# B rows of a state-space scan from memory broadcasts instead of TensorE spreads, and the output stored inside the last expert layer

## The chip, the cores and the metric

One core of a Trainium2 chip runs the whole program. The metric is the device time of one execution in microseconds, median of three runs; lower is better.

## The reference

The network has four layers on x of 16 images, 128 channels, 16 x 16 pixels in f32 (4096 tokens). Each layer is a mixer and then a mixture of experts (top 2 of 8), both added to x. The change touches the mixer of layer 1, a state-space scan, and the end of the last experts stage.

```
xz = norm(x) @ in_proj.T ;  xin, z = split(xz)            # 256 channels each
xc = silu(conv4(xin) + b)
dt, B, C = split(xc @ x_proj.T)                            # 8, 16 and 16 columns
dt = softplus(dt @ dt_proj.T + bias) ;  A = -exp(A_log)
h_t = exp(dt_t * A) * h_(t-1) + (dt_t * x_t) * B_t         # 16 states for each channel, restarted per image
y_t = sum over the 16 states of h_t * C_t ;  + xc * D ;  * silu(z) ;  @ out_proj.T
...
out = x + experts(layer 3)                                 # the last addition, then stored as [image, channel, pixel]
```

## The kernel before, in words

Everything is f32 and the image set stays in SBUF as 128 partitions x 4096 columns. The program is a row of stages; each is a block in which every engine has its own instruction list written by hand, with semaphores between them, and a stage starts when all engines have left the one before. SP (the queue that issues plain DMAs) works strictly in order.

**The inputs of the scan** (`state_space_inputs`, L620 to L791). TensorE projects, VectorE convolves, TensorE computes the 8 + 16 + 16 columns, and VectorE evacuates them (L767). SP writes the 32 rows of B and C to memory (`core.bc`, L663). VectorE then splits the 16 rows of B into three bf16 parts whose sum is B: three casts (L774) and two subtractions (L778, the first of which waits for the write to memory because it overwrites B), and SP stacks the parts as 48 rows (`m.bs`, L667). Beside this TensorE computes the time steps in two halves (L707), ScalarE evacuates them (L733), and the softplus follows as VectorE L784, ScalarE L738 (Exp) and L742 (Ln), VectorE L790 and L791. In VectorE's list the split stands ahead of L784. GpSimd fills `m.pick`, 0/1 matrices that pick one state out of the 48 rows.

**The scan** (`state_space_scan`, L794 to L1024). There are 8 chunks of 512 tokens (two images) and 16 states, so 128 steps. One step handles 2 halves x 512 = 1024 columns on 128 partitions:

- ScalarE writes the decay exp(dt * a) into PSUM (L924).
- The input is (dt * x) * B. Row B must stand on all 128 partitions. In three steps of four VectorE multiplies (L950): `m.dtx` from SBUF with a B row that TensorE has spread into PSUM with `pick` (L874). In every fourth step GpSimd multiplies (`make_input`, L1001), with a B row that a DMA has broadcast from memory into the one buffer `b_row` (L849).
- VectorE scans (L962): decay from PSUM, input from SBUF, state into one of four SBUF buffers.
- GpSimd multiplies the state by row C (`weigh`, L1011); row C comes by a broadcast DMA into one of four buffers (L844). Both inputs and the output lie in SBUF.
- TensorE sums the products over the states in PSUM (L888), three steps behind in its list (`LAG`). At step 2 of the next chunk VectorE reads that sum (`finish`, L980 and L984).

VectorE's list is: product of step n+1, scan of step n. A scan needs that GpSimd has weighed the state of four steps earlier.

**Experts and store.** At the end of an experts stage SP loads the results of the experts back from memory, 8 loads of 512 KB (L1294), and VectorE adds them to x in 4 groups of 16 instructions (L1961). Layers 0, 2 and 3 do this, layer 1 doesn't. After layer 3 comes a stage `store` (L2126): 32 transposes on TensorE (L2134), 8 evacuations on ScalarE (L2140), 4 stores of 4 images (L2149).

Of the kernel before, what the change touches and what calls it, by code (L numbers as in the profile page):

```python
# [23 lines left out]
P = 128  # L24
# [595 lines left out]
def state_space_inputs(nc, core, w, m):  # L620
# [3 lines left out]
    with stage(nc, core, "ssin", "in_w", "w_in", "cleared", "proj", "proj_out", "conved", "silu", "xproj", "xproj_out", "split",  # L624
               "stacked", "bc_out", "dt_mm", "dt_v", "dt_abs", "dt_exp", "dt_ln", "a_exp", "chain") as (s, buf):
# [8 lines left out]
        room = m.dtx[:, :, :].rearrange("p h t -> p (h t)").bitcast(BF16)  # L634
        parts = [room[:, q * T:(q + 1) * T] for q in range(3)]
# [12 lines left out]
        with nc.Block(no_gpsimd_drain=True) as block:  # L648
            @block.sync
            def _(sp):  # L650
                zero_last(core, sp)
                sp.dma_start(in_w[:, :], w["L1_in_wT"]).then_inc(s["in_w"], 16)
                sp.dma_start(dt_w[:, :], w["L1_dt_wT"]).then_inc(s["w_in"], 16)
                sp.dma_start(vecs[:, :, :], w["L1_vecs"]).then_inc(s["w_in"], 16)
                sp.dma_start(m.a[:, :, :], w["L1_A_log"]).then_inc(s["w_in"], 16)
                sp.dma_start(m.d[:, :], w["L1_D"]).then_inc(s["w_in"], 16)
                sp.dma_start(m.out_w[:, :, :], w["L1_out_wT"]).then_inc(s["w_in"], 16)
                sp.wait_ge(s["cleared"], 2)
                for at, lo, n in ((0, 0, DTR), (64, DTR, NS), (96, DTR + NS, NS)):
                    sp.dma_start(x_w[:, :, at:at + n], w["L1_x_wT"][:, :, lo:lo + n]).then_inc(s["w_in"], 16)  # L660
                sp.wait_ge(s["xproj_out"], NB)
                for q in range(2):
                    sp.dma_start(core.bc[q * NS:(q + 1) * NS, :], xd[64 + 32 * q:64 + 32 * q + NS, :]).then_inc(s["bc_out"], 16)  # L663
                sp.wait_ge(s["bc_out"], 32)
                sp.wait_ge(s["split"], 3)
                for q in range(3):
                    sp.dma_start(m.bs[q * NS:(q + 1) * NS, :], parts[q][64:64 + NS, :]).then_inc(s["stacked"], 16)  # L667
                sp.wait_ge(s["stacked"], 48)

            @block.gpsimd  # L670
            def _(pool):
                pool.memset(x_w[:, :, :], 0.0).then_inc(s["cleared"], 1)
                pool.memset(xin[:, :, :, 0:LEAD], 0.0).then_inc(s["cleared"], 1)

                pool.memset(m.pick[:, :, :], 0.0).then_inc(s["cleared"], 1)
                for q in range(3):
                    pool.wait_ge(s["cleared"], 3 + q)
                    pool.affine_select(out=m.pick[:, :, :], in_=m.pick[:, :, :], compare_op=ALU.not_equal, fill=1.0,
                                       base=-NS * q, pattern=[[-1, NS], [0, P]], channel_multiplier=1)\
                        .then_inc(s["cleared"], 1)  # L680
                pool.wait_ge(s["cleared"], 6)
# [71 lines left out]
            def _(dve):  # L753
# [18 lines left out]
                rest = xd[64:64 + NS, :]  # L772
                for q in range(3):
                    chain(dve.tensor_copy(parts[q][64:64 + NS, :], rest))  # L774
                    if q == 0:
                        dve.wait_ge(s["bc_out"], 32)
                    if q < 2:
                        chain(dve.tensor_tensor(rest, rest, parts[q][64:64 + NS, :], ALU.subtract))  # L778
                dve.sem_inc(s["split"], 3)
                for h in range(HALVES):  # L780
                    if h == 1:
                        dve.wait_ge(s["stacked"], 48)
# [11 lines left out]
def state_space_scan(nc, core, m):  # L794

    EVERY, DEEP, LAG, FINISH = 4, 4, 3, 2
    Q = P // 2
    BY_DVE = NS - NS // EVERY
    with stage(nc, core, "scan", "b_bc", "cleared", "skip", "decay", "input", "input_p", "h", "hc", "summed", "y_read",
               *(f"c_in{q}" for q in range(DEEP)), "b_in") as (s, buf):  # L800
# [10 lines left out]
        b_row = buf("b", [P, BANK])  # L811
# [11 lines left out]
        b_bc, y_ps = [bank(4), bank(5)], [bank(6), bank(7)]  # L823
# [12 lines left out]
        with nc.Block(no_gpsimd_drain=True) as block:  # L836
            @block.sync
            def _(sp):
# [7 lines left out]
                def load_b(c, n):  # L846
                    if c is not first or n >= EVERY:
                        sp.wait_ge(s["input_p"], pool_step(c, n))
                    sp.dma_start(b_row[:, :], core.bc[n, chunk(c)].partition_broadcast(P)).then_inc(s["b_in"], 16)  # L849

                def loads(c):
                    for n in range(NS):
                        if n % EVERY == 0:
                            load_b(c, n + EVERY - 1)
                        load_c(c, n)
# [7 lines left out]
                sp.wait_ge(s["b_in"], NB * NS // EVERY * 16)  # L863

            @block.tensor
            def _(pe):
                def spread(c, n):

                    if by_pool(n):
                        return  # L870
                    d = dve_step(c, n)
                    if d >= 2:
                        pe.wait_ge(s["input"], d - 1)
                    pe.matmul(b_bc[(n - n // EVERY) % 2], m.pick[:, n, :], m.bs[:, chunk(c)], start=True, stop=True)\  # L874
                        .then_inc(s["b_bc"], 1)

                def spreads(c, n):
                    if n == 0:
                        spread(c, 0)
                    if n < NS - 1:  # L880
                        spread(c, n + 1)

# [23 lines left out]
                for c in range(NB):  # L906
                    for n in range(NS):
                        spreads(c, n)
                        if n >= LAG:
                            add_up(c, n - LAG)  # L910
                        elif c:
                            add_up(c - 1, n + NS - LAG)
                for n in range(NS - LAG, NS):
                    add_up(NB - 1, n)
# [25 lines left out]
            def _(dve):  # L940
                def product(c, n):
                    if by_pool(n):
                        return
                    d = dve_step(c, n)
                    dve.wait_ge(s["b_bc"], d + 1)
# [4 lines left out]
                    dve.tensor_tensor(inp[n % 3], m.dtx[:, :, chunk(c)], over(b_bc[(n - n // EVERY) % 2], 1, HALVES), ALU.mult)\  # L950
# [45 lines left out]
            def _(pool):  # L996
                def make_input(c, n):

                    pool.wait_ge(s["b_in"], pool_step(c, n) * 16 + 16)
                    wait_turn(pool, s["h"], c * NS + n - 2, core.passed)  # L1000
                    pool.tensor_tensor(inp[n % 3], m.dtx[:, :, chunk(c)], over(b_row[:, :], 1, HALVES), ALU.mult)\  # L1001
# [25 lines left out]
def state_space(nc, core, w, m):  # L1027

    with ExitStack() as ctx:
# [4 lines left out]
        m.bs = buf("bs", [3 * NS, T], BF16)  # L1034
        m.pick = buf("pick", [3 * NS, NS, P], BF16)
# [95 lines left out]
def experts(nc, core, layer, w, act_fn, score, n_tiles, capacity=None, bias=True, shared=None,  # L1131
            meanwhile=None, mixed=None, scanned=None, add_after=True):
# [13 lines left out]
    with stage(nc, core, f"ex{layer}", "gate_in", "stats", "var", "std", "normed", "turned_in", "cm", "gated", "shifted", "exped",  # L1146
               "masked", "ranked", "placed", "totals", "copied", "routed", "rows", "made", "summed", "chain", "w_all", *(f"x_in{v}" for v in range(TURN)), "turned", "ready", "h", "act", "y", "y_read",
               "b_in0", "b_in1", "b_in2", "b_in3", "sh_in", "sh_h", "sh_act", "sh_y", "sh_sum",
               "stats_m", "var_m", "std_m", "scaled", "normed_m", "turned_m", "cm_m", "prod", "prod_added", "taken",
# [97 lines left out]
        with nc.Block() as block:  # L1247
            @block.sync
            def _(sp):
# [49 lines left out]
            def _(pe):  # L1299
# [207 lines left out]
                with pe.Fori(0, n_turns) as k:  # L1507
# [6 lines left out]
                    down(k, TURN - 1)  # L1514

            @block.scalar
            def _(act):
# [608 lines left out]
def store(nc, core, out):  # L2126

    with stage(nc, core, "out", "turned", "copied", "stored") as (s, buf):
        y = buf("y", [P, B, HW])
        with nc.Block(no_gpsimd_drain=True) as block:  # L2130
            @block.tensor
            def _(pe):
                for j in range(J):
                    pe.transpose(core.ps[:, j * P:(j + 1) * P], core.x_tm[:, j, :], core.ident[:, :]).then_inc(s["turned"], 1)  # L2134

            @block.scalar
            def _(act):
                for c in turns(act, NB, 4):
                    wait_turn(act, s["turned"], c * 4 + 4, core.passed)
                    act.activation(y[:, bass.ds(c * 2, 2), :], core.ps[:, bass.ds(c * BANK, BANK)]  # L2140
                                   .rearrange("p (b n) -> p b n", b=2), ACT.Copy).then_inc(s["copied"], 1)

            @block.sync
            def _(sp):
                zero_last(core, sp)
                view = out.rearrange("b c n -> c b n")
                for q in range(4):
                    sp.wait_ge(s["copied"], 2 * q + 2)
                    sp.dma_start(view[:, 4 * q:4 * q + 4, :], y[:, 4 * q:4 * q + 4, :]).then_inc(s["stored"], 16)  # L2149
                sp.wait_ge(s["stored"], 64)  # L2150


def metaformer(nc, w, out):
    with ExitStack() as ctx:
# [35 lines left out]
        with nc.sbuf_tensor("ss_gate", [P, HALVES, T], F32) as m.gate, nc.sbuf_tensor("ss_out_w", [P, HALVES, C], F32) as m.out_w:  # L2190
            state_space(nc, core, w, m)
            with nc.sbuf_tensor("wfin", [C, C], F32) as core.wfin:
# [9 lines left out]
                ACT.Gelu, "prob", TILES, shared=w["L3_shared"])  # L2202
        store(nc, core, out)
# [68 lines left out]
```

## Time and profile before

| what | us |
|---|---|
| median of 3 runs (2009.25 to 2016.25) | 2012.88 |
| the profiled execution's own time | 2016.96 |
| its span, first to last instruction | 2015.2 |
| VectorE / GpSimd / TensorE / ScalarE busy in the span | 1257.0 / 946.8 / 1383.2 / 780.9 |

The profile is of one execution. "Busy" is the time that an engine's records cover. Records of consecutive instructions of one engine overlap a little, so the distance from one start to the next is what an instruction costs when the engine never stops. A record also contains the time in which the instruction has started and is held. DVE is VectorE, ACT ScalarE, POOL GpSimd, PE TensorE, SPq the queue of SP.

### The profile page before, as it was taken

The numbers are of one execution on the slowest core, as the hardware profiler recorded it, in microseconds if no ns is written. First come the engines' busy times: TensorE is split into PE (matmuls) and PEld (weight loads), VectorE is DVE, ScalarE is ACT, GpSimd is POOL, SyncE is SP. The second block draws the span as 40 slices with busy tenths as digits, with TensorE's granted clock in tenths as the row PEclk, the third lists the DMA queues.
The fourth block names the chain that finished last, engine by engine and source line by source line (L and its number), as shares of the span: only waits on it lengthen the run. The fifth ranks groups of instructions, "written<-read, shape, count | busy, mean of one in ns | idle before, by whom it ended". The sixth has DMA issues, their size and how long they took to land. (4 is left out here: it accounts for less than half of the span.)

```text
span 2015.2 us, 33996 instructions
## 1 busy us (share of the span) xinstructions
PE 1383.2 (69%) x8944; PEld 1006.5 (50%) x8945; DVE 1257.0 (62%) x2846; ACT 780.9 (39%) x1818; POOL 946.8 (47%) x797
## 2 busy tenths in 40 slices
PE   4699648893383656666665329744799466999992
PEld 2488537892231111111114329733699335899992
DVE  5499873235777999999995652268333485512334
ACT  2399423341255444444442314322233134543441
POOL 1100067652100899999991664507475201733551
PEclk7599758996685676666666559955799767999996
DMA  3800213223000444434442102151222303111224
GB/s 134 334 3 1 94 41 85 80 64 93 10 10 8 114 103 102 103 102 103 104 104 97 42 22 63 48 170 51 64 86 61 99 1 124 53 48 44 67 63 125
DMA packets 131468, 157.26 MB, mean 78 GB/s; under 512 B 19658, under 2 KB 96047, under 8 KB 130784
## 3 DMA queue, kind: packets, MB, share of 16 engines
q1 hardware_dynamic: 113968, 125.57, 22.3%
q0 software_dynamic: 17408, 30.60, 4.6%
q8 instruction: 40, 0.66, 0.1%
q14 instruction: 52, 0.43, 0.1%
HBM read 101.30 MB, written 59.64 MB: 80 GB/s over the span
## 5 line engine op out<-in xcount | busy, mean ns | idle before, releaser
L1989 POOL DMA_INDIRECT results<-ex_y,ex_x x288 | 290.4, 1008 | 276.5 <-DVE ex_y L1951 173.2
L1982 POOL DMA_INDIRECT slots<-ex_row,ex_idx x256 | 255.4, 998 | 233.8 <-DVE ex_idx L1728 131.0
L888 PE MATMUL ps<-xn_cm,ident 64*64 64x512 f32 x1024 | 213.2, 918 | 112.7 <-POOL xn_cm L1011 112.6
L1499 PEld LDWEIGHTS ps<-ex_w_all,ex_hid 128*128 128x128 f32 x2304 | 278.5, 192 | 7.0 <-issue 0.6
L1499 PE MATMUL ps<-ex_w_all,ex_hid 128*128 x2304 | 280.7, 275 | 0.1
L1488 PE MATMUL ps<-ex_xT,ex_w 128*128 128x256 f32 x1152 | 279.1, 386 | 0.7 <-DVE ex_xT L1937 0.7
L1642 ACT ACTIVATE ex_hid<-ps,ex_w_all 128x256 f32<-128x256 f32 x416 | 174.3, 470 | 253.6 <-PE ps L1488 252.1
L924 ACT ACTIVATE ps<-ss_dt_room,ss_a 128x510 f32 (+1 forms) x256 | 166.0, 680 | 235.9 <-DVE xn_cm L962 138.6
L1488 PEld LDWEIGHTS ps<-ex_xT,ex_w 128*128 128x128 f32 x1152 | 212.5, 195 | 24.5 <-DVE ex_xT L1937 1.1
L1011 POOL TENSOR_TENSOR xn_cm<-xn_cm,xn_tm 128x1024 f32<-128x1024 f32 x64 | 150.4, 2350 | 130.1 <-DVE xn_cm L962 130.1
L1951 DVE TENSOR_TENSOR ex_y<-ps,ex_w_all 128x256 f32<-128x256 f32 x104 | 44.2, 425 | 195.4 <-PE ps L1499 195.4
L1011 POOL TENSOR_TENSOR xn_cm<-scan_h,xn_tm 128x1024 f32<-128x1024 f32 x64 | 149.2, 2352 | 15.3 <-PE ps L888 15.3
L888 PEld LDWEIGHTS ps<-xn_cm,ident 64*64 64x64 f32 x1024 | 36.0, 179 | 215.2 <-POOL xn_cm L1011 204.3
L1935 DVE COPY ex_w<-ex_w_all 128x512 f32 x152 | 66.5, 438 | 115.8 <-PE ps L1488 77.8
L508 ACT ACTIVATE inv_diag<-inv_ones_at,inv_tap 128x64 f32<-128x64 f32 x480 | 116.9, 336 | 12.7 <-PE ps L548 8.3
L548 PE MATMUL ps<-inv_pad,inv_diag 64*64 64x256 f32 x1920 | 112.8, 390 | 9.1 <-ACT inv_diag L508 5.7
L594 DVE SCALAR_TENSOR_TENSOR inv_acc<-inv_pad,inv_tap,inv_acc 128x256 f32<-128x256 f32 x288 | 115.0, 480 | 0.0
L962 DVE TENSOR_TENSOR_SCAN xn_cm<-ps,xn_tm 128x1024 f32<-128x1024 f32 x48 | 109.5, 2282 | 0.0
L548 PEld LDWEIGHTS ps<-inv_pad,inv_diag 64*64 64x64 f32 x1920 | 97.4, 135 | 22.5 <-issue 11.9
L243 PE MATMUL ps<-ident,xn_tm 128*128 128x128 f32 x96 | 25.7, 459 | 109.6 <-DVE xn_tm L227 109.6
L1308 PE MATMUL ps<-ident,ex_row 128*128 128x128 f32 x128 | 34.5, 438 | 92.5 <-DVE ex_row L1668 92.4
L1642 ACT ACTIVATE ex_hid<-ps 128x256 f32<-128x256 f32 x160 | 52.7, 381 | 101.9 <-PE ps L1488 101.9
(390 smaller groups left out, 2301.2 us busy)
## 6 DMA issues: line engine op xcount, KB each, us to landing
xn_tm<-bc SPq DMA_DIRECT2D x128, 256.0 KB, 3.5
ex_x<-slots SPq DMA_DIRECT2D x152, 129.0 KB, 2.2
slots<-fill SPq DMA_DIRECT2D x18, 924.5 KB, 16.1
ex_row<-results SPq DMA_DIRECT2D x32, 512.0 KB, 7.2
ex_w_all<-in_L_experts SPq DMA_DIRECT2D x24, 578.0 KB, 8.1
scan_b<-bc SPq DMA_DIRECT2D x32, 256.0 KB, 3.6
results<-ex_y,ex_x POOLq DMA_INDIRECT x288, 2.3
results<-fill SPq DMA_DIRECT2D x4, 1024.0 KB, 24.8
```

The costliest lines, as they stand in the source:

```text
L508: act.activation(diag[n % DIAGS][:, :], ones_at[:, :], ACT.Copy, scale=tap[u][:, k:k + 1])\
L548: last = pe.matmul(prod(u, way)[o:o + Q, :].rearrange(square, y=SIDE), d[r:r + Q, :], window(u, k)[r:r + Q], start=m == 0, stop=m == pairs ...
L594: dve.scalar_tensor_tensor(acc[u][:, :, :], window(u, k), tap[u][:, k:k + 1], acc[u][:, :, :], ALU.mult, ALU.add).then_inc(s["v_done"], 1)
L888: last = pe.matmul(y_ps[h][o:o + Q, :], core.ident[r:r + Q, r:r + Q], rows[r:r + Q, h, :], start=False, stop=stop)
L924: last = act.activation(decay[u][:, h, :, 1:HW], src[:, :, 1:HW], ACT.Exp, scale=m.a[:, h, n:n + 1])
L962: dve.tensor_tensor_scan(h_st[n % DEEP].rearrange("p h n -> p (h n)"), decay[n % 2].rearrange("p h b n -> p (h b n)"), inp[n % 3].rearrang ...
L1011: pool.tensor_tensor(hc[n % 2], h_st[n % DEEP], over(c_row[n % DEEP], 1, HALVES), ALU.mult)\
L1488: last = pe.matmul(h_ps[u % 2][:, f, :], w1(w1buf[u % 2], f), xT[u % 2][:, :], start=True, stop=True)
L1499: last = pe.matmul(y_ps[u % 2][:, t, :], hid[u % 2][:, f, t * P:(t + 1) * P], of(e, at, at + C), start=f == 0, stop=f == FT - 1)
L1642: act.activation(hid[u % 2][:, f, :], h_ps[u % 2][:, f, :], act_fn, bias=of(e, B1 + f, B1 + f + 1) if bias else 0.0).then_inc(s["act"], 1)
L1982: pool.indirect_dma_start(core.slots, bass.IndirectOffsetOnAxis(ap=idx[:, k, g * GJ + j:g * GJ + j + 1], axis=0), row[k][:, g * GJ + j, :] ...
L1989: pool.indirect_dma_start(core.results, bass.IndirectOffsetOnAxis(ap=xbuf[v][:, t, C:C + 1].bitcast(I32), axis=0), ybuf[v][:, t, :], None, ...
```

## The change

The split, the stack and the picking matrices go, and so do TensorE's spreads. SP now broadcasts a row of B from memory for every step into one of four SBUF buffers, and VectorE's product reads `m.dtx` and that buffer. In SP's list the B load of step n+1 stands ahead of the C load of step n. TensorE's sums no longer have the lag. The stage `store` goes; its transposes, evacuations and stores are appended to the lists of the last experts stage, each transpose waiting for its own addition, with `core.xn_cm` as buffer. In all experts stages that load results back, the loads of groups 2 and 3 wait until group 0 and group 1 have landed.

```
 state_space_inputs
-                sp.wait_ge(s["split"], 3)
-                for q in range(3):
-                    sp.dma_start(m.bs[q * NS:(q + 1) * NS, :], parts[q][64:64 + NS, :]).then_inc(s["stacked"], 16)
-                sp.wait_ge(s["stacked"], 48)
...
-                pool.memset(m.pick[:, :, :], 0.0).then_inc(s["cleared"], 1)
-                for q in range(3):
-                    pool.wait_ge(s["cleared"], 3 + q)
-                    pool.affine_select(out=m.pick[:, :, :], in_=m.pick[:, :, :], compare_op=ALU.not_equal, fill=1.0,
-                                       base=-NS * q, pattern=[[-1, NS], [0, P]], channel_multiplier=1)\
-                        .then_inc(s["cleared"], 1)
...
-                rest = xd[64:64 + NS, :]
-                for q in range(3):
-                    chain(dve.tensor_copy(parts[q][64:64 + NS, :], rest))
-                    if q == 0:
-                        dve.wait_ge(s["bc_out"], 32)
-                    if q < 2:
-                        chain(dve.tensor_tensor(rest, rest, parts[q][64:64 + NS, :], ALU.subtract))
-                dve.sem_inc(s["split"], 3)
 state_space_scan
-        b_row = buf("b", [P, BANK])
+        b_row = [buf(f"b{q}", [P, BANK]) for q in range(DEEP)]
+        b_in = [s[f"b_in{q}"] for q in range(DEEP)]
...
                 def load_b(c, n):
-                    if c is not first or n >= EVERY:
-                        sp.wait_ge(s["input_p"], pool_step(c, n))
-                    sp.dma_start(b_row[:, :], core.bc[n, chunk(c)].partition_broadcast(P)).then_inc(s["b_in"], 16)
+                    if c is not first or n >= DEEP:
+                        if by_pool(n):
+                            sp.wait_ge(s["input_p"], pool_step(c, n))
+                        else:
+                            sp.wait_ge(s["input"], dve_step(c, n) - 2)
+                    sp.dma_start(b_row[n % DEEP][:, :], core.bc[n, chunk(c)].partition_broadcast(P)).then_inc(b_in[n % DEEP], 16)
                 def loads(c):
+                    load_b(c, 0)
                     for n in range(NS):
-                        if n % EVERY == 0:
-                            load_b(c, n + EVERY - 1)
+                        if n < NS - 1:
+                            load_b(c, n + 1)
                         load_c(c, n)
...
-                    pe.matmul(b_bc[(n - n // EVERY) % 2], m.pick[:, n, :], m.bs[:, chunk(c)], start=True, stop=True)\
-                        .then_inc(s["b_bc"], 1)
...
                     for n in range(NS):
-                        spreads(c, n)
-                        if n >= LAG:
-                            add_up(c, n - LAG)
-                        elif c:
-                            add_up(c - 1, n + NS - LAG)
-                for n in range(NS - LAG, NS):
-                    add_up(NB - 1, n)
+                        add_up(c, n)
...
-                    dve.wait_ge(s["b_bc"], d + 1)
+                    dve.wait_ge(b_in[n % DEEP], (c * (NS // DEEP) + n // DEEP) * 16 + 16)
...
-                    dve.tensor_tensor(inp[n % 3], m.dtx[:, :, chunk(c)], over(b_bc[(n - n // EVERY) % 2], 1, HALVES), ALU.mult)\
+                    dve.tensor_tensor(inp[n % 3], m.dtx[:, :, chunk(c)], over(b_row[n % DEEP][:, :], 1, HALVES), ALU.mult)\
                         .then_inc(s["input"], 1)
 experts
                 for g in range(4 if add_after else 0):
+                    if g >= 2:
+                        sp.wait_ge(b_in[g - 2], 32)
                     for k in range(2):
                         sp.dma_start(back[k][:, 8 * g:8 * g + 8, :], results[:, k, 8 * g:8 * g + 8, :]).then_inc(b_in[g], 16)
+                if out is not None:
+                    view = out.rearrange("b c n -> c b n")
+                    y = core.xn_cm[:, :].rearrange("c (b n) -> c b n", b=B)
+                    for g in range(4):
+                        sp.wait_ge(s["copied_out"], 2 * g + 2)
+                        sp.dma_start(view[:, 4 * g:4 * g + 4, :], y[:, 4 * g:4 * g + 4, :]).then_inc(s["stored_out"], 16)
+                    sp.wait_ge(s["stored_out"], 64)
...
+                if out is not None:
+                    for j in range(J):
+                        pe.wait_ge(s["summed"], 16 * (j // 8) + 8 + j % 8 + 1)
+                        pe.transpose(core.ps[:, j * P:(j + 1) * P], core.x_tm[:, j, :], core.ident[:, :]).then_inc(s["turned_out"], 1)
...
+                if out is not None:
+                    for n in range(NB):
+                        act.wait_ge(s["turned_out"], 4 * n + 4)
+                        act.activation(core.xn_cm[:, n * BANK:(n + 1) * BANK], bank(n), ACT.Copy).then_inc(s["copied_out"], 1)
 metaformer: the call of store() goes, the last experts() is given out=out
```

## Rows read from the trace of the kernel before

**Rows 1.** Busy time in the scan: us, busy (count), clock, DMA share, GB/s.
```profile
core 0: us, PE busy (x) PEld busy (x) DVE busy (x) ACT busy (x) POOL busy (x), PEclk, DMA share, GB/s
655.60:1065.00 409.40, 265.30 (x1175) 46.81 (x1174) 403.07 (x245) 166.57 (x257) 371.04 (x160) 0.65 0.42 103
```

**Rows 2.** VectorE in time order: start us, us, line, out<-in, count.
```profile
774.16 1.19 DVE L950 TENSOR_TENSOR xn_tm<-ss_dtx,ps 128x1024 f32<-128x1024 f32 x1
775.28 2.28 DVE L962 TENSOR_TENSOR_SCAN xn_cm<-ps,scan_in 128x1024 f32<-128x1024 f32 x1
777.48 2.26 DVE L962 TENSOR_TENSOR_SCAN scan_h<-ps,xn_tm 128x1024 f32<-128x1024 f32 x1
```

**Rows 3.** GpSimd in time order, same stretch; idle time before in brackets.
```profile
774.32 2.35 POOL L1011 TENSOR_TENSOR xn_cm<-xn_cm,xn_tm 128x1024 f32<-128x1024 f32 x1 [0.48 <-DVE xn_cm L962]
776.63 2.35 POOL L1001 TENSOR_TENSOR xn_tm<-ss_dtx,scan_b 128x1024 f32<-128x1024 f32 x1
778.93 2.35 POOL L1011 TENSOR_TENSOR xn_cm<-xn_cm,xn_tm 128x1024 f32<-128x1024 f32 x1
```

**Rows 4.** Instructions by line in layer 0's mixer: ns min/median/max, first and last start.
```profile
L488 POOL COPY inv_pad<-xn_cm x16: 411/413/637, 93.1 to 196.1; 128x256 f32 x12, 128x256 f32<-128x256 f32 x4
L594 DVE SCALAR_TENSOR_TENSOR inv_acc<-inv_pad,inv_tap,inv_acc x4: 472/476/622, 111.6 to 112.9; 128x256 f32<-128x256 f32 x4
L594 DVE SCALAR_TENSOR_TENSOR inv_acc<-inv_pad,inv_tap,inv_acc x33: 470/472/474, 112.9 to 125.6; 128x256 f32<-128x256 f32 x33
```

**Rows 5.** The same in time order: three collisions, then a pair without one.
```profile
111.56 0.48 DVE L594 SCALAR_TENSOR_TENSOR inv_acc<-inv_pad,inv_tap,inv_acc 128x256 f32<-128x256 f32 x1
111.67 0.64 POOL L488 COPY inv_pad<-xn_cm 128x256 f32 x1 [1.11 <-DVE inv_acc L599]
112.25 0.41 POOL L490 COPY inv_tap<-taps 128x49 f32 x1
127.02 0.23 POOL L490 COPY inv_tap<-taps 128x49 f32 x1
129.12 0.75 DVE L606 TENSOR_TENSOR x_tm<-x_tm,ps 128x256 f32<-128x256 f32 x2
129.38 0.41 POOL L488 COPY inv_pad<-xn_cm 128x256 f32 x1 [2.14 <-DVE inv_acc L599]
```

**Rows 6.** VectorE, TensorE and ScalarE around the split, in time order.
```profile
613.90 2.28 DVE L774 CAST ss_dtx<-xn_tm 16x4096 bf16<-16x4096 f32 x1
616.34 4.43 DVE L784 SCALAR_TENSOR_TENSOR xn_cm<-ss_dt_room 128x4096 f32<-128x4096 f32 x1 [0.15 <-DVE ss_dtx L774]
596.45 26.02 PE L707 MATMUL ps<-xn_tm,ssin_dt_w 8*128 x32 [1.13 <-DVE xn_tm L767]
609.03 0.69 ACT L733 ACTIVATE ss_dt_room<-ps,ssin_vecs  x1 [1.02 <-PE ps L707]
620.80 3.62 ACT L738 ACTIVATE xn_cm<-xn_cm 128x4096 f32<-128x4096 f32 x1 [11.08 <-DVE xn_cm L784]
629.15 4.42 DVE L784 SCALAR_TENSOR_TENSOR ss_dtx<-ss_dt_room 128x4096 f32<-128x4096 f32 x1 [8.39 <-ACT ss_dt_room L733]
```

**Rows 7.** The first instructions of the scan on SP and VectorE.
```profile
654.46 0.38 SPq L849 DMA_DIRECT2D scan_b<-bc  x1
655.61 2.35 DVE L950 TENSOR_TENSOR xn_tm<-ss_dtx,ps 128x1024 f32<-128x1024 f32 x2 [2.06 <-PE ps L874]
```

**Rows 8.** DMA issues in the scan: count, KB each, median us to landing.
```profile
xn_tm<-bc SPq DMA_DIRECT2D x128, 256.0 KB, 3.5
scan_b<-bc SPq DMA_DIRECT2D x31, 256.0 KB, 3.6
```

**Rows 9.** The tail of the program in time order; the last row gives issue to landing.
```profile
1979.41 11.50 SPq L1294 DMA_DIRECT2D ex_row<-results  x8
1985.54 17.76 DVE L1961 SCALAR_TENSOR_TENSOR x_tm<-ex_row,wt,x_tm 128x128 f32<-128x128 f32 x64 [11.08 <-DMA ex_row<-results]
2007.79 2.73 ACT L2140 ACTIVATE out_y<-ps  x5 [0.26 <-PE ps L2134]
DMA to landing us min/median/max: 3.0/3.5/4.2
```

More of the change, by code:

```diff
@@ L620, in state_space_inputs @@
 def state_space_inputs(nc, core, w, m):
-    with stage(nc, core, "ssin", "in_w", "w_in", "cleared", "proj", "proj_out", "conved", "silu", "xproj", "xproj_out", "split",
-               "stacked", "bc_out", "dt_mm", "dt_v", "dt_abs", "dt_exp", "dt_ln", "a_exp", "chain") as (s, buf):
+    with stage(nc, core, "ssin", "in_w", "w_in", "cleared", "proj", "proj_out", "conved", "silu", "xproj", "xproj_out", "bc_out",
+                "dt_mm", "dt_v", "dt_abs", "dt_exp", "dt_ln", "a_exp", "chain") as (s, buf):
         in_w = buf("in_w", [C, 4 * P])
@@ L633, in state_space_inputs @@
         xd = core.xn_tm[:, :, :].rearrange("p j c -> p (j c)")
-        room = m.dtx[:, :, :].rearrange("p h t -> p (h t)").bitcast(BF16)
-        parts = [room[:, q * T:(q + 1) * T] for q in range(3)]
         image = "p (b n) -> p b n"
@@ L673, in _ @@
                 pool.memset(xin[:, :, :, 0:LEAD], 0.0).then_inc(s["cleared"], 1)
-                pool.memset(m.pick[:, :, :], 0.0).then_inc(s["cleared"], 1)
-                for q in range(3):
-                    pool.wait_ge(s["cleared"], 3 + q)
-                    pool.affine_select(out=m.pick[:, :, :], in_=m.pick[:, :, :], compare_op=ALU.not_equal, fill=1.0,
-                                       base=-NS * q, pattern=[[-1, NS], [0, P]], channel_multiplier=1)\
-                        .then_inc(s["cleared"], 1)
-                pool.wait_ge(s["cleared"], 6)
+                pool.wait_ge(s["cleared"], 2)
             @block.tensor
@@ L769, in _ @@
                 dve.wait_ge(s["xproj_out"], NB)
-                rest = xd[64:64 + NS, :]
-                for q in range(3):
-                    chain(dve.tensor_copy(parts[q][64:64 + NS, :], rest))
-                    if q == 0:
-                        dve.wait_ge(s["bc_out"], 32)
-                    if q < 2:
-                        chain(dve.tensor_tensor(rest, rest, parts[q][64:64 + NS, :], ALU.subtract))
-                dve.sem_inc(s["split"], 3)
                 for h in range(HALVES):
-                    if h == 1:
-                        dve.wait_ge(s["stacked"], 48)
                     dve.wait_ge(s["dt_v"], (h + 1) * NB)
@@ L794, in state_space_scan @@
 def state_space_scan(nc, core, m):
-    EVERY, DEEP, LAG, FINISH = 4, 4, 3, 2
+    EVERY, DEEP, FINISH = 4, 4, 2
     Q = P // 2
     BY_DVE = NS - NS // EVERY
-    with stage(nc, core, "scan", "b_bc", "cleared", "skip", "decay", "input", "input_p", "h", "hc", "summed", "y_read",
-               *(f"c_in{q}" for q in range(DEEP)), "b_in") as (s, buf):
+    with stage(nc, core, "scan", "cleared", "skip", "decay", "input", "input_p", "h", "hc", "summed", "y_read",
+               *(f"c_in{q}" for q in range(DEEP)), *(f"b_in{q}" for q in range(DEEP))) as (s, buf):
         room_tm = core.xn_tm[:, :, :].rearrange("p j c -> p (j c)").rearrange("p (q n) -> p q n", q=4)
@@ L822, in state_space_scan @@
                  for u in range(2)]
-        b_bc, y_ps = [bank(4), bank(5)], [bank(6), bank(7)]
+        y_ps = [bank(4), bank(5)]
         def by_pool(n):
@@ L862, in _ @@
                     sp.wait_ge(c_in[q], NB * NS // DEEP * 16)
-                sp.wait_ge(s["b_in"], NB * NS // EVERY * 16)
+                    sp.wait_ge(b_in[q], NB * NS // DEEP * 16)
             @block.tensor
             def _(pe):
[L867 to L873, printed above, removed]
-                    pe.matmul(b_bc[(n - n // EVERY) % 2], m.pick[:, n, :], m.bs[:, chunk(c)], start=True, stop=True)\
-                        .then_inc(s["b_bc"], 1)
[L877 to L881, printed above, removed]
                 def quarters(rows, stop):
@@ L943, in product @@
                         return
-                    d = dve_step(c, n)
-                    dve.wait_ge(s["b_bc"], d + 1)
+                    dve.wait_ge(b_in[n % DEEP], (c * (NS // DEEP) + n // DEEP) * 16 + 16)
                     if n == 0 and c is not first:
@@ L997, in make_input @@
                 def make_input(c, n):
-                    pool.wait_ge(s["b_in"], pool_step(c, n) * 16 + 16)
+                    pool.wait_ge(b_in[n % DEEP], (c * (NS // DEEP) + n // DEEP) * 16 + 16)
                     wait_turn(pool, s["h"], c * NS + n - 2, core.passed)
-                    pool.tensor_tensor(inp[n % 3], m.dtx[:, :, chunk(c)], over(b_row[:, :], 1, HALVES), ALU.mult)\
+                    pool.tensor_tensor(inp[n % 3], m.dtx[:, :, chunk(c)], over(b_row[n % DEEP][:, :], 1, HALVES), ALU.mult)\
                         .then_inc(s["input_p"], 1)
@@ L1033, in state_space @@
         m.xc = buf("xc", [P, HALVES, T])
-        m.bs = buf("bs", [3 * NS, T], BF16)
-        m.pick = buf("pick", [3 * NS, NS, P], BF16)
         m.a, m.d = buf("a", [P, HALVES, NS]), buf("d", [P, HALVES])
@@ L1131, in experts @@
 def experts(nc, core, layer, w, act_fn, score, n_tiles, capacity=None, bias=True, shared=None,
-            meanwhile=None, mixed=None, scanned=None, add_after=True):
+            meanwhile=None, mixed=None, scanned=None, add_after=True, out=None):
     add_before = mixed == "grouped"
@@ L1148, in experts @@
                "b_in0", "b_in1", "b_in2", "b_in3", "sh_in", "sh_h", "sh_act", "sh_y", "sh_sum",
-               "stats_m", "var_m", "std_m", "scaled", "normed_m", "turned_m", "cm_m", "prod", "prod_added", "taken",
+               "stats_m", "var_m", "std_m", "scaled", "normed_m", "turned_m", "cm_m", "prod", "prod_added", "taken", "turned_out", "copied_out", "stored_out",
                *(meanwhile.SIGNALS if meanwhile is not None else ()),
@@ L2123, in _ @@
                     dve.tensor_tensor(core.x_rows[:, at], core.x_rows[:, at], core.ps[:, at], ALU.add)
[L2126 to L2150, printed above, removed]
 def metaformer(nc, w, out):
@@ L2201, in metaformer @@
         experts(nc, core, 3, {"gate_wT": w["L3_gate_wT"], "gate_b": w["L3_gate_b"], "experts": w["L3_experts"]},
-                ACT.Gelu, "prob", TILES, shared=w["L3_shared"])
-        store(nc, core, out)
+                ACT.Gelu, "prob", TILES, shared=w["L3_shared"], out=out)
         core.last_stage[0].close()
```

## The prediction

> **What bounds the kernel now.** I read the busy table of the page first, then the stretches that the change touches. In the scan the busy table by window shows VectorE at 403.07 of 409.40 us and GpSimd at 371.04, while TensorE and ScalarE have room [rows 1]. The time order says the same from the inside: products and scans follow each other without a gap, 1.12 us from a product's start to the next (774.16 to 775.28) and 2.20 us for a scan (775.28 to 777.48) [rows 2]. Four steps therefore cost VectorE 3 x 1.12 + 4 x 2.20 = 12.2 us. In the same four steps GpSimd has five instructions, four weighings and one input, 2.30 us from start to start (776.63 to 778.93), 11.5 us; it waits 0.48 us now and then [rows 3]. So two engines are nearly full side by side. What decides is whether they can stay side by side.
>
> **What the product reads.** Before, VectorE's product takes one operand from SBUF and one from PSUM; the scan does the same. After, the product takes both from SBUF, while GpSimd reads two operands from SBUF nearly all the time. That pairing doesn't exist in the scan of before, but it exists in layer 0's mixer, where VectorE's multiply-adds (two SBUF tensors) run beside a few GpSimd copies. The copy of 256 columns takes 411 to 413 ns normally and 637 at most, and the multiply-add next to it 622 instead of 472 [rows 4]. The time order shows why [rows 5]. VectorE's instruction starts at 111.56. GpSimd's copy starts at 111.67 and ends 0.64 later, 0.23 more than its normal time: as if it had only begun at 111.90, about when the first instruction had streamed its 256 columns. The next multiply-add is the one that takes 622, 0.15 more, behind the copy. The next copy, 0.23 us normally (at 127.02), takes 0.41. Away from the copies the 33 multiply-adds lie between 470 and 474 [rows 4]. At 129.38 a copy runs beside a VectorE addition that has one operand in PSUM, and takes its normal 0.41 [rows 5]. So here two-SBUF instructions of VectorE and reading instructions of GpSimd exclude each other, both ways, and the form with PSUM doesn't. I carry this to the scan: a product and a GpSimd multiply can't run at the same time any more.
>
> The Trainium skill ("SBUF — State Buffer", section "Who interferes with whom") has it as a rule: a VectorE instruction with two SBUF inputs contends with a GpSimd instruction that reads SBUF, and the second fully blocks until the first has finished. The trace agrees with 637 against 411 ns. Taken literally, with whole records as the locked time, it gives the upper end of the sum below.
>
> **The scan, worked out.** There are 128 + 32 = 160 GpSimd instructions and 96 products that now take turns. By start distances: 160 x 2.30 + 96 x 1.12 = 368.0 + 107.5 = 475.5 us. The scans (VectorE, one operand in PSUM) still run beside GpSimd: four of them, 8.8 us, fit into the 11.5 us of GpSimd. So the sum of the two kinds becomes the bound: 14.9 us for four steps instead of 12.2. Against the stretch of 409.4 us [rows 1] that is +66. The `finish` reads (one PSUM operand) were part of VectorE's 403 and now lie beside GpSimd; they cost nothing more, as VectorE has 2.7 us of slack in four steps, and if that cover were gone they would add no more than they cost already.
> - Low end: the lock may be shorter than the record. The 33 undisturbed multiply-adds start 0.40 us apart ((125.6 - 112.9) / 32 [rows 4]), so the one behind 111.56 was due at 111.96; it lost 0.15 and so got its turn at about 112.11, while the copy had begun at 111.90: a lock of 0.21 of its 0.41 us, 0.20 free. 160 x (2.30 - 0.20) + 96 x 1.12 = 443.5, +34.
> - High end: whole records exclude each other. 160 x 2.35 + 96 x 1.20 = 491 [rows 2, 3], and the first scan, 2.2 us, in which nothing is to be weighed yet: 493, +84.
> I take +66, nearest to the distances at which both engines are seen to run.
>
> **The B loads.** The scan has 256 loads of 256 KB in place of 160 [rows 8]. The DMA share was 0.42 at 409 us; 0.42 x 256 / 160 x 409.4 / 475 = 0.58, so the engines have room. A load of B for step n+2 stands in SP's list behind the C load of step n, which waits until GpSimd has weighed step n-4. From there: issue 0.38 [rows 7], landing 3.6 [rows 8], product 1.12, scan 2.20, weighing 2.30, and the state of step n+2 is weighed 9.6 us after that of step n-4, six steps away. At 3.7 us a step they lie 22 us apart. The load isn't late; I count 0 (to +10, if VectorE must wait for a load where it could have used a gap). At the start it is late: the first product ran at 655.61 [rows 7]; now B's first row is issued at about 654.46 and lands 3.6 later, at 658.1: +2.5.
>
> **TensorE in the scan.** It loses 96 spreads and keeps the sums. These wait for GpSimd as before. Their clock is 0.65 on average [rows 1] and may sink; with all sums at the lower of the two levels, TensorE's 265.30 busy us (which hold the spreads too) would be at most 345 (x 0.65 / 0.5) of 475. Nothing there; bounds -1 to +3.
>
> **The inputs of the scan.** Five split instructions go from VectorE; the last ends at 616.18 (613.90 + 2.28), and only then L784 starts [rows 6]. Its input was complete at 609.72 (609.03 + 0.69), so L784 of the first half moves up by 6.6 us and the Exp to 614.2. The second half then becomes late for another reason: TensorE's time steps end at 622.47 (596.45 + 26.02) whatever VectorE does [rows 6]. ScalarE's eighth evacuation then ends at 622.5 + 0.7 = 623.2, and the second L784 starts there instead of at 629.15: -5.9. All that follows is the same chain. Bounds -6.6 (the first half's shift) and 0. The GpSimd work on `pick` and SP's stack lie beside this chain and give nothing.
>
> **The tail.** VectorE's 64 additions run from 1985.54 for 17.76 us without a gap, to 2003.3 [rows 9]; the gate on groups 2 and 3 doesn't slow them: the loads of a group take 6.1 us from the first issue (1979.41) to the first addition (1985.54), group 0's landing releases group 2 at 1985.5, so that it is there at about 1991.7, and it is needed half way, at 1994.4; group 3 follows. In layers 0 and 2 likewise 0 (-1 to +2 each; in layer 2 the semaphore already stands at 32, so the gate is open). What is behind the waiting SP are only the group loads themselves and the stores. Before, the last evacuation ends at 2010.52 [rows 9]. After, the transposes and evacuations of 28 of the 32 pieces lie beside the additions, and the last ones follow 2003.3 by a transpose of some 0.5 and an evacuation of 0.6 with a semaphore between: 2004.6, 5.9 earlier. The last of the four stores then runs alone and lands in 3.0 us rather than 4.2 [rows 9]: together -7.0 (bounds -8 and -4).
>
> **The sum.** -5.9 + 2.5 + 66 - 7.0 = +55.6 on the profiled execution's 2016.96, which is 2072.6. That execution lies 4.1 above the median of the runs, 2012.88, so I predict 2068. By the skill's rule taken literally (whole records, +84) it would be 2086.
>
> **Rivals.**
> 1. *The two engines don't exclude each other in the scan* (the broadcast row is read twice, and the collisions seen are short copies). Then VectorE stays the bound at 12.2 us for four steps, and the change gives -5.9 + 2.5 - 7.0 = -10.4: 2002, faster. It decides where a product's record stays near 1.2 us and GpSimd's near 2.35. Against it: every collision in layer 0's mixer stretched both sides. Chance 0.08.
> 2. *Half a lock*: GpSimd's multiply, 2.2 ns a column where VectorE's product needs 1.1, leaves room in between, and each product costs the pair half. 160 x 2.30 + 96 x 0.56 = 422, so the stretch is bounded near 422 to 430: +13 to +20, and the total is about 2016 to 2025. Against it: the copy was held for the whole of the multiply-add's stream, not half. Chance 0.08.
> 3. *Worse order*: a product waits on average half a GpSimd instruction, 1.15 us, and VectorE doesn't get it back because the scan behind it also feeds GpSimd. 96 x 1.15 = 110 instead of 66: 2112. For it: VectorE's list is in order, and a blocked product blocks the scan behind it. Against it: a scan (2.20) is about as long as a GpSimd instruction (2.30), so the two fall into step, and four states may be outstanding. Chance 0.09.
>
> **How the numbers follow.** The forecast, locks in full with the bounds of its terms, has 0.75. Its own range goes from 2012.88 + 34 + 2.5 - 6.6 - 8 - 3 = 2032 to 2012.88 + 84 + 2.5 - 4 + 3 = 2098, the ends of the smaller terms not all at once. I give 2037 to 2095. Below 0.3% (6 us, which a measurement of this kernel can't tell from no change) lies only rival 1: faster 0.08; same 0.03 (the low part of rival 2); slower 0.89.
>
> **What would show it.** In the changed kernel's rows: products of VectorE well above 1.20 us on average, and GpSimd's multiplies above 2.35 (a lock is inside the record); busy shares of both engines near full and the stretch from the first product to the last weighing near 475 us; the second L784 about 6 us sooner after L707's end; the last store issued about 1.8 us after the last addition. Products at 1.2 and multiplies at 2.35 in a stretch near 410 us would make the prediction wrong. Multiplies at 2.35 with VectorE idle before products on DMA landings would put the loss with the loads, not with the lock.

## The result and the profile after

The changed kernel takes 2078.27 us (median of 4 runs, 2075.76 to 2080.04) against 2013.76 us for the kernel before (4 runs): ratio 1.0322, 95% interval 1.0299 to 1.0345. It is 64.5 us slower; 55.6 slower was forecast. Its profiled execution took 2079.69 us, 62.7 more than the one of before.

Where the 62.7 us lie, by the two time orders:

| stretch | before | after | difference | forecast |
|---|---|---|---|---|
| up to the first time-step matmul | 596.45 | 595.48 | -1.0 | 0 |
| from there to the second half's magnitude (L784, after: L762) | 32.70 | 27.25 | -5.45 | -5.9 |
| from there to the scan's first VectorE memset | 24.29 | 24.36 | +0.1 | 0 |
| from there to the first product | 2.17 | 5.31 | +3.1 | +2.5 |
| first product to last weighing | 409.4 | 485.9 | +76.5 | +66 |
| from there to the last addition's end | 938.3 | 935.2 | -3.1 | 0 |
| from there to the end of the span | 11.9 | 4.45 | -7.45 | -7.0 |

The scan is the whole loss. Its row by window, to set beside [rows 1] (the same columns):

```profile
652.40:1138.30 485.90, 243.61 (x1072) 41.68 (x1072) 455.99 (x245) 163.51 (x252) 445.61 (x160) 0.57 0.67 137
```

VectorE's busy time rose from 403 to 456 us, GpSimd's from 371 to 446, with the same instructions of the same shapes. Busy time grew by waiting inside the records. The scan's lines in the changed kernel (ns min/median/max, first and last start):

```profile
L910 DVE TENSOR_TENSOR xn_tm<-ss_dtx,scan_b x64: 1192/1290/3360, 652.4 to 1120.4; 128x1024 f32<-128x1024 f32 x64
L971 POOL TENSOR_TENSOR xn_cm<-scan_h,xn_tm x64: 2340/3322/3367, 665.4 to 1135.9; 128x1024 f32<-128x1024 f32 x64
L971 POOL TENSOR_TENSOR xn_cm<-xn_cm,xn_tm x64: 2332/2350/3327, 657.3 to 1131.3; 128x1024 f32<-128x1024 f32 x64
L922 DVE TENSOR_TENSOR_SCAN xn_cm<-ps,xn_tm x48: 2275/2277/2283, 654.8 to 1126.8; 128x1024 f32<-128x1024 f32 x48
```

The product still has a shortest record of 1.19 us, as in [rows 2], but the longest is 3.36: 2.17 more, nearly a whole GpSimd instruction. The weighings stand in two rows of 64, by the buffer that holds the state. Both have about the old 2.35 at their shortest [rows 3]. In the first row the median is 3.32, 0.97 more than its shortest and nearly a whole product; in the second it is still 2.35, and only the longest reaches 3.33. So many weighings are stretched by about 0.9 us, but not all. On average a product takes 1.72 us (165.4 us of records / 96) and a GpSimd multiply 2.81 (449.3 / 160). The scan, with its decay in PSUM, has not moved. In time order, VectorE and then GpSimd over the same 30 us:

```profile
767.53 2.29 DVE L922 TENSOR_TENSOR_SCAN scan_h<-ps,xn_tm 128x1024 f32<-128x1024 f32 x1 [0.32 <-POOL xn_tm L961]
770.07 6.25 DVE L910 TENSOR_TENSOR xn_tm<-ss_dtx,scan_b 128x1024 f32<-128x1024 f32 x2 [0.24 <-DVE scan_h L922]
776.24 2.28 DVE L922 TENSOR_TENSOR_SCAN xn_cm<-ps,xn_tm 128x1024 f32<-128x1024 f32 x1
778.44 1.19 DVE L910 TENSOR_TENSOR scan_in<-ss_dtx,scan_b 128x1024 f32<-128x1024 f32 x1
...
769.60 5.64 POOL L971 TENSOR_TENSOR xn_cm<-scan_h,xn_tm 128x1024 f32<-128x1024 f32 x2
778.60 3.24 POOL L971 TENSOR_TENSOR xn_cm<-xn_cm,xn_tm 128x1024 f32<-128x1024 f32 x1 [3.36 <-DVE xn_cm L922]
```

Both ways of losing can be read here. At 778.44 VectorE's product comes first and takes its 1.19; GpSimd's weighing starts 0.16 later and takes 3.24 instead of 2.35. At 770.07, the border between two chunks, two products stand side by side in VectorE's list. GpSimd is already in a weighing, so the first product waits for it; the second waits for the next weighing: 6.25 us for two. Then GpSimd has nothing left to weigh and sits idle for 3.36 us until the first scan of the new chunk.

VectorE's wait for loads of B is small. The longest waits of the two engines (us in total, times, longest):

```profile
POOL xn_cm L971 <- DVE xn_cm L922: 141.7, 10, 117.9
DVE scan_h L922 <- POOL scan_in L961: 17.9, 7, 2.8
POOL xn_cm L971 <- PE ps L855: 9.0, 7, 1.3
DVE xn_tm L910 <- DMA scan_b<-bc: 5.2, 1, 5.2
```

The one long wait for a load is at the scan's start (the +3.1 of the table). The longest wait of the first row is GpSimd's way to the scan; the other nine come to 23.8 us.

The inputs of the scan and the tail, in time order (compare [rows 6] and [rows 9]):

```profile
595.48 26.24 PE L695 MATMUL ps<-xn_tm,ssin_dt_w 8*128 x32 [1.13 <-DVE xn_tm L755]
622.73 4.42 DVE L762 SCALAR_TENSOR_TENSOR ss_dtx<-ss_dt_room 128x4096 f32<-128x4096 f32 x1 [9.23 <-ACT ss_dt_room L721]
2055.69 17.76 DVE L1936 SCALAR_TENSOR_TENSOR x_tm<-ex_row,wt,x_tm 128x128 f32<-128x128 f32 x64 [10.89 <-DMA ex_row<-results]
2074.01 0.60 ACT L1618 ACTIVATE xn_cm<-ps 128x512 f32<-128x512 f32 x1 [0.45 <-PE ps L1485]
```

The second magnitude starts 1.0 us behind TensorE's last time step (595.48 + 26.24 = 621.72), no longer behind the split. The last evacuation ends at 2074.6, 1.2 us behind the last addition (2073.45), and the last store is issued right behind it.

### The profile page after: what moved, and what is told of

It reads as the page before. It is cut to its first block and busy times, and to the rows that moved or that the text cites. A ratio compares the mean times of both kernels' runs of the same rounds, so it can differ in the third digit from the quotient of the medians.

```text
span 2077.9 us, 34039 instructions
## 1 busy us (share of the span) xinstructions
PE 1363.2 (66%) x8848; PEld 999.0 (48%) x8849; DVE 1293.8 (62%) x2841; ACT 781.8 (38%) x1818; POOL 1014.3 (49%) x793
## 5 line engine op out<-in xcount | busy, mean ns | idle before, releaser
L855 PE MATMUL ps<-xn_cm,ident 64*64 64x512 f32 x1024 | 233.0, 1005 | 196.9 <-POOL xn_cm L971 196.9
L971 POOL TENSOR_TENSOR xn_cm<-xn_cm,xn_tm 128x1024 f32<-128x1024 f32 x64 | 178.1, 2783 | 142.9 <-DVE xn_cm L922 141.7
L971 POOL TENSOR_TENSOR xn_cm<-scan_h,xn_tm 128x1024 f32<-128x1024 f32 x64 | 189.2, 2975 | 9.3 <-PE ps L855 9.0
L910 DVE TENSOR_TENSOR xn_tm<-ss_dtx,scan_b 128x1024 f32<-128x1024 f32 x64 | 120.0, 1884 | 7.0 <-DMA scan_b<-bc 5.2
```

Source lines behind the costliest of these rows:

```text
L855: last = pe.matmul(y_ps[h][o:o + Q, :], core.ident[r:r + Q, r:r + Q], rows[r:r + Q, h, :], start=False, stop=stop)
L971: pool.tensor_tensor(hc[n % 2], h_st[n % DEEP], over(c_row[n % DEEP], 1, HALVES), ALU.mult)\
```

## The experiments

The theory: a VectorE product with two SBUF operands and a GpSimd instruction that reads SBUF exclude each other. The rivals: the 256 loads, or their place in SP's queue, make the product late; TensorE's list (no lag, lower clock) makes GpSimd's weighing late. "Stretch" is from the first product to the end of the last weighing.

### One operand: ScalarE copies the row into PSUM, and the product reads it there, or not

The loads stay as in the changed kernel. ScalarE copies each row into one of two PSUM banks, and the product waits for that copy.

```
+                def bring(c, n):
+                    if by_pool(n):
+                        return
...
+                    act.activation(b_bc[(n - n // EVERY) % 2], b_row[n % DEEP][:, :], ACT.Copy).then_inc(s["b_up"], 1)
...
-                    dve.tensor_tensor(inp[n % 3], m.dtx[:, :, chunk(c)], over(b_row[n % DEEP][:, :], 1, HALVES), ALU.mult)\
+                    dve.tensor_tensor(inp[n % 3], m.dtx[:, :, chunk(c)], over(b_bc[(n - n // EVERY) % 2], 1, HALVES), ALU.mult)\
```

> The changed kernel, but ScalarE copies each broadcast B row from SBUF into PSUM and VectorE's product reads it there: the same loads in the same order, one more hop, one product operand in PSUM. Theory (product and GpSimd exclude each other because the product has two SBUF operands): products 1.2 us, GpSimd multiplies 2.35 us, the stretch from first product to last weighing about 412 us instead of 486, total about 2005. Rival 1 (the loads, 256 instead of 160, or their place in SP's queue cost the time): stretch stays near 486, total near 2078. Rival 2 (TensorE's list without the lag, its lower clock): also near 2078.

Its twin makes the copies and waits for them, but its product reads `b_row` as in the changed kernel. The two kernels differ in that one operand.

> As the run with ScalarE's copies into PSUM, which are made and waited for, but the product reads the row in SBUF: the two differ in one operand. Theory (exclusion by two SBUF operands): products 1.7 us on average and GpSimd multiplies 2.8, stretch 480 to 495, total 2072 to 2088. Rivals (loads, TensorE): the same time as the run that reads PSUM, within 0.3%.

Measured: with the operand in PSUM 2006.69 us, ratio to before 0.9956 (0.9940 to 0.9971); with the operand in SBUF 2081.89, ratio 1.0332 (1.0309 to 1.0355). One operand makes 75.2 us. The product, a weighing and ScalarE's copy in the kernel with PSUM (the first two as above; the last a row by line: count, busy us, mean ns, idle before):

```profile
L924 DVE TENSOR_TENSOR xn_tm<-ss_dtx,ps x64: 1190/1196/1222, 649.3 to 1049.5; 128x1024 f32<-128x1024 f32 x64
L985 POOL TENSOR_TENSOR xn_cm<-scan_h,xn_tm x64: 2346/2357/2385, 662.5 to 1062.2; 128x1024 f32<-128x1024 f32 x64
...
L887 ACT ACTIVATE ps<-scan_b 128x512 f32<-128x512 f32 x96 | 57.8, 602 | 150.6 <-DMA scan_b<-bc 147.3 <-DVE xn_tm L924 3.2
```

And in the twin:

```profile
L924 DVE TENSOR_TENSOR xn_tm<-ss_dtx,scan_b x64: 1191/1210/3366, 651.1 to 1120.1; 128x1024 f32<-128x1024 f32 x64
L985 POOL TENSOR_TENSOR xn_cm<-scan_h,xn_tm x64: 2337/3342/3368, 666.3 to 1136.0; 128x1024 f32<-128x1024 f32 x64
```

With PSUM no product or weighing is stretched, and the stretch is 415 us (649.3 to 1064.6); in the twin it is 487. Loads, their order and TensorE's list are the same in both, so neither can make the 75 us. TensorE's granted clock is 0.61 of full speed in the stretch of the one and 0.57 in that of the other, a mixture of its two levels (1.2 and 2.4 GHz); it is busy for 237 of 415 us and 246 of 487, and GpSimd waits for it for 15.5 us in the one and 8.8 in the twin. Both rivals fall. The 415 are 6 more than the 409 of before, and that takes what the inputs had gained: 2006.69 is no better than the tail alone (2005.33, below). Part of it is the start, where the first scan now stands 3.9 us behind the first product instead of 2.3, and another 2.9 us are three waits of later products for ScalarE's copy; the rest was not followed up.

### The loads of B left out

```
                 def load_b(c, n):
                     if c is not first or n >= DEEP:
-                        if by_pool(n):
-                            sp.wait_ge(s["input_p"], pool_step(c, n))
-                        else:
-                            sp.wait_ge(s["input"], dve_step(c, n) - 2)
+                        return
```

> The changed kernel, but only the first four B rows are loaded and used for all steps (124 of the 128 B loads are left out, so the scan's input is not the reference's). Theory (exclusion): the stretch stays at 475 to 486 us, total about 2070 to 2078, products and multiplies as long as in the changed kernel. Rival 1 (loads): the stretch falls to about 410, total about 2003.

Measured: 2076.2 us in one run, stretch 486.0 (648.2 to 1134.2).

```profile
L907 DVE TENSOR_TENSOR xn_tm<-ss_dtx,scan_b x64: 1192/1292/3360, 648.2 to 1116.3; 128x1024 f32<-128x1024 f32 x64
L968 POOL TENSOR_TENSOR xn_cm<-scan_h,xn_tm x64: 2340/3323/3392, 662.0 to 1131.9; 128x1024 f32<-128x1024 f32 x64
```

These rows of product and weighing are as long as in the changed kernel with 124 of 128 B loads gone. The loads cost nothing here beyond the start.

### The border between chunks

```
+        third, fourth = buf("in2", [P, 2 * BANK]), buf("in3", [P, 2 * BANK])
...
                         if n < NS - 1:
                             product(c, n + 1)
+                        elif not last:
+                            product(c + 1, 0)
                         scan(c, n)
```

> The changed kernel with a fourth input buffer, so that the first product of a chunk is made ahead of the last scan of the chunk before instead of behind it, and its B row is loaded one place earlier. In the changed kernel two products stand side by side at each of the 7 chunk borders (one record of 6.25 us for the two), and GpSimd then sits idle for 3.4 us; its waits for VectorE's scans beyond the first sum up to 24 us. Theory (these borders are why the scan took 486 us and not the 475 of the sum): the stretch falls by 10 to 25, total 2053 to 2068. Rival (the exclusion alone sets the time, and idle GpSimd time only moves elsewhere): within 4 us of 2078.

Measured: 2064.16 us (2061.84 to 2067.18), ratio to before 1.0246 (1.0224 to 1.0269), 14 less than the changed kernel. The stretch is 471.1 (650.1 to 1121.2), 4 below the sum of 475.5. What GpSimd's weighings waited for (us in total, times) is now:

```profile
  DVE xn_cm L923: 115.5, 1
  PE ps L858: 9.2, 7
```

Only the first wait for a scan is left; the 23.8 us of the other nine are gone. So the border was the larger part of the idle time that the sum had left out.

### All products on VectorE

```
         def by_pool(n):
-            return n % EVERY == EVERY - 1
+            return False
...
                     for n in range(NS):
-                        if n % EVERY == 1:
-                            make_input(c, n + 2)
                         weigh(c, n)
```

> The changed kernel, but VectorE makes all 128 products and GpSimd only weighs: VectorE has more to do, the two together less. Theory (the bound is the sum of the times that exclude each other): 128 x 2.30 + 128 x 1.12 = 438 instead of 475.5, with the 10 us that the changed kernel took above its sum 448; VectorE alone has 442. Stretch 440 to 455, total 2033 to 2047. Rival (every product costs VectorE a wait of its own, 76 / 96 = 0.8 us): 442 + 128 x 0.8 = 544, total about 2136.

Measured: 2057.54 us (2053.94 to 2058.98), ratio 1.0208 (1.0186 to 1.0231). The direction is the theory's, and the rival of 2136 falls, but the size missed: the stretch is 464.6 (653.8 to 1118.4), above the 440 to 455. The sum, 438, is here below what VectorE needs by itself (442 with the `finish` reads), so it can't be the bound alone. The time order of both engines shows what happens:

```profile
784.95 2.28 DVE L922 TENSOR_TENSOR_SCAN scan_h<-ps,xn_tm 128x1024 f32<-128x1024 f32 x1
787.15 1.19 DVE L910 TENSOR_TENSOR scan_in<-ss_dtx,scan_b 128x1024 f32<-128x1024 f32 x1
788.26 2.28 DVE L922 TENSOR_TENSOR_SCAN xn_cm<-ps,xn_tm 128x1024 f32<-128x1024 f32 x1
...
768.14 4.53 DVE L910 TENSOR_TENSOR xn_tm<-ss_dtx,scan_b 128x1024 f32<-128x1024 f32 x2 [0.24 <-DVE scan_h L922]
...
L971 POOL TENSOR_TENSOR xn_cm<-xn_cm,xn_tm x64: 2347/3237/3243, 658.7 to 1110.4; 128x1024 f32<-128x1024 f32 x64
```

Inside a chunk VectorE goes on without a gap (3.3 us a step) and GpSimd, which has time here, pays with 0.89 us (3.237 - 2.347) in most weighings. At the border VectorE pays again: 4.53 us for two products, some 2.2 more than undisturbed. The seven borders make 16 of the 23 us by which the stretch exceeds 442.

### The tail alone, with and without the gate

The scan of before, and of the change only the output stored in the last experts stage and the gated loads:

> The kernel before with the change's last part alone: output stored inside the last experts stage, gated result loads. Theory (the whole loss is in the scan, the tail gains): from the last addition to the end of the span 4.5 us instead of 11.9, so 7 to 8 us faster than before, about 2006. Rival (the additions or the gate cost what the stage saved): 2011 to 2016.

Measured: 2005.33 us (2003.47 to 2008.11), ratio 0.9956 (0.9940 to 0.9971): about 9 us faster than before. The last addition ends at 1998.2 and the span at 2002.7, 4.5 later.

```profile
1980.48 17.76 DVE L1978 SCALAR_TENSOR_TENSOR x_tm<-ex_row,wt,x_tm 128x128 f32<-128x128 f32 x64 [11.16 <-DMA ex_row<-results]
```

Without the two gate lines:

> The tail alone without the gate on the result loads of groups 2 and 3. Theory (the loads are served in order, and the gated ones arrive before they are needed): the same as the tail with the gate, within 1.5 us. Rival (the gate lets group 0 land sooner): 1 to 3 us slower than with it.

Measured: 2007.35 us (2004.13 to 2008.96), ratio 0.9963 (0.9949 to 0.9978). The medians lie 2.0 us apart, as the rival has it, but the intervals of the two ratios overlap over most of their length, so a cost or gain of the gate of a few us can't be told. In the two profiles VectorE's additions start 6.2 us (1974.26 to 1980.48) and 6.1 us (1975.77 to 1981.84) behind the first load, which speaks against the rival's reason, an earlier landing of group 0.

### The tail, with the split kept and spread out

The scan of before with its PSUM operand, the change's tail, and the split kept but laid into VectorE's idle time:

```
+                part(0)
+                dve.wait_ge(s["bc_out"], 32)
+                subtract(0)
+                part(1)
+                magnitude(0)
+                subtract(1)
+                part(2)
+                dve.wait_ge(s["stacked"], 48)
+                magnitude(1)
```

`part` is a cast, `magnitude` is L784; SP stacks each part as soon as it is ready.

> The scan of the kernel before (products read PSUM), with the change's tail and with the split kept but spread out: the first half's L784 stands between the second cast and the second subtraction, and each part is stacked when it is ready. Theory (the split cost 5 to 6 us only because it stood ahead of L784, the tail 7 to 8, and the scan is best with the PSUM operand): second L784 some 4 to 6 us sooner after the time steps, total 1999 to 2003. Rival (the split is needed early, or the gain of the inputs stage is lost to the later stack): as the tail alone, 2005.

Measured: 1999.15 us (1996.10 to 2000.32), ratio 0.9921 (0.9899 to 0.9942), 15 us faster than before and 79 faster than the changed kernel.

```profile
594.13 23.92 PE L707 MATMUL ps<-xn_tm,ssin_dt_w 8*128 x32 [1.13 <-DVE xn_tm L767]
621.45 4.43 DVE L775 SCALAR_TENSOR_TENSOR ss_dtx<-ss_dt_room 128x4096 f32<-128x4096 f32 x1 [3.09 <-DMA ss_bs<-ss_dtx]
```

The second magnitude stands 27.3 us behind the first time step, as in the changed kernel (27.25), and not 32.7 as before: the gain of leaving the split out can be had with the split. It waits for something else here, though. TensorE's time steps took 23.9 us in this profile and ended at 618.05, and the second magnitude waited 3.09 us for the stacked parts.

## Why the prediction was right, and where it was not

- **The exclusion.** The forecast took it from a handful of collisions in layer 0's mixer [rows 4, 5]. What it held against rival 1, that every collision there stretched both sides, is more than the rows say: each stretched the instruction that came second. The twin kernels show the exclusion in the scan: one operand, 75 us, both engines' records stretched only when the operand is in SBUF. Rival 1 (no exclusion, about 410 us) and rival 2 (half a lock, 422 to 430) fall with a stretch of 485.9. The longest product waited 2.17 us, against 2.30 from one GpSimd start to the next, and a stretched weighing 0.89 to 0.97, against 1.12 for a product: more than half.
- **The size of the scan: the step that was too small.** The forecast had +66, as 475.5 us of instructions that take turns, with no idle time; measured were +76.5. Two terms were wrong, in opposite directions, and that they nearly cancel is luck. The products did not cost GpSimd their whole 107.5 us: its 160 records sum to 449.3 us, 73 more than 160 x 2.35. A weighing that met a product lost 0.89 to 0.97 us and not 1.12, and some products, such as the second one of each border, ran while GpSimd had nothing to do. And GpSimd was idle for 39 us, which the sum set at nothing: 4.9 at the start, 23.8 in nine waits for scans, 9.0 for TensorE, 1.4 others. That it would be idle could be read beforehand: [rows 1] have it busy for 371.04 of 409.40 us, idle for 38.4. Records and idle time come to 488, some 2.5 above the stretch, as records overlap; the sum by start distances counted 8 us of overlap (160 x 0.05), and that is the rest of the miss. The 23.8 us are nearly all the borders (seven times 3.36), where two products follow each other without a scan between; the forecast worked with four steps inside a chunk. With one product of each border moved ahead of the last scan, these waits were gone and the time was 14 us shorter.
- **Rival 3** (each product waits half a GpSimd instruction and VectorE doesn't get it back, 110 us) had the mechanism of the border, but put it at every product. Products beyond 1.20 us cost VectorE 165.4 - 114.4 = 51 us in all (both rows of products by line, after and before), and not 110.
- **The loads.** The forecast's 0 beyond the start holds (2076.2 without them), though a load of B took 4.8 us in the median, not the 3.6 of [rows 8]. At the start they cost 3.1, not 2.5.
- **TensorE.** No cost, as put: the twins have the same list and 75 us between them. GpSimd waited for TensorE's sums for 9.0 us, and for 15.3 in the kernel before.
- **The inputs**: -5.45 for -5.9. TensorE's time steps became the late ones, as the forecast said.
- **The tail**: -7.45 for -7.0. The last store was issued 1.2 us behind the last addition, where 1.8 was forecast.
- **Not foreseen**: -1.0 ahead of the scan's inputs and -3.1 behind the scan. The change touches little there; executions of one kernel differ by as much (2009.25 to 2016.25 for the kernel before). No cause was sought.

## What to carry to other kernels

Where VectorE and GpSimd are both nearly full, look at where each VectorE operand lies before moving one: an instruction with one operand in PSUM ran beside GpSimd's multiplies here, and the same instruction with two in SBUF took turns with them. The stretch then came near the sum of the two engines' times (475.5 us; measured 485.9, and 471.1 with the borders mended), not near the larger of them. It is an estimate and not a bound: stretched instructions lost less than a whole turn, and idle time at loop borders added to it. And a step that costs time only by its place in an engine's list can be moved there instead of being taken out.

## What the runs showed of the hardware

- The lock is nearly as long as the instructions: 2.17 us of a GpSimd multiply of 2.30 (a product's longest record less its shortest), 0.97 us of a product of 1.12 (median less shortest in the row of weighings from `scan_h`). The Trainium skill ("SBUF — State Buffer", section "Who interferes with whom") says that a VectorE instruction with two SBUF inputs contends with a GpSimd instruction that reads SBUF, and that the contention is an exclusive lock; these numbers agree with it.
- In the rows shown, the one that starts second pays. At 778.44 the product starts first, and the weighing of 778.60 takes 3.24 us. At 769.60 a weighing starts first, and the product of 770.07 waits; it then gets in between two weighings that stand back to back (6.25 us for two products, 5.64 for two weighings). With all products on VectorE, it went through the inside of a chunk at full speed and GpSimd's weighings took 3.24 us in the median.
- ScalarE's copies of a 128 x 512 row from SBUF to PSUM (0.60 us each) ran beside both engines without stretching either: 1.20 and 2.35 us stayed.
